# A graph network on one core: the segmented softmax with its running maximum, mask and exponents rearranged between VectorE and ScalarE

## The diff under test

The mask no longer marks the start of a segment but its last edge, and is stored as LAST. The scan takes the maximum with the new score first and adds the mask behind it, so that r holds, at each edge, the maximum as the next edge has to see it. One difference d = score - r(previous) then serves both exponents: the rescaling factor is exp(-relu(d)), the weight exp(-relu(-d)). DVE makes d alone; ScalarE makes the two Relu parts into a tile `gap` and waits for them, before one Exp with scale -1.

```diff
-            nc.vector.tensor_scalar(st[:, :], keep[:, :], -1.0, BIG, ALU.add, ALU.mult)
+            nc.vector.tensor_scalar(st[:, :], en[:, :], -1.0, BIG, ALU.add, ALU.mult)
...
-        start = [m.sb(f"start{k}", [P, CH]) for k in slots]
+        ends = [m.sb(f"ends{k}", [P, CH]) for k in slots]
...
-        ed = [m.sb(f"ed{k}", [P, 2, CH]) for k in slots]
+        ed = [m.sb(f"ed{k}", [P, CH]) for k in slots]
+        gap = m.sb("gap", [P, 2, CH])
         ex = [m.sb(f"ex{k}", [P, 2, CH]) for k in slots]
-        rp = m.sb("rp", [P, CH])
...
-            ch3, ch4 = Chain(dve, S["ch3"], 3), Chain(dve, S["ch4"], 1)
+            ch3, ch4 = Chain(dve, S["ch3"], 2), Chain(dve, S["ch4"], 1)
...
             def maximum(n, k, q, old):
                 ch3.at(n)
                 dve.wait_ge(S["s"], n + 1)
-                dve.wait_ge(s_start[k], 16 * (q + 1))
+                dve.wait_ge(s_ends[k], 16 * (q + 1))
                 if old:
                     dve.wait_ge(S["ex"], n - SL + 1)
-                sc = bS[:, :]
                 ch3(v.tensor_copy(r[k][:, 0:1], r[(k - 1) % SL][:, CH:CH + 1]))
-                ch3(v.tensor_tensor_scan(r[k][:, 1:CH + 1], start[k][:, :], sc, r[k][:, 0:1], ALU.add, ALU.max))
-                v.tensor_tensor(ed[k][:, 1, :], sc, r[k][:, 1:CH + 1], ALU.subtract)
-                ch3(v.tensor_tensor(rp[:, :], r[k][:, 0:CH], start[k][:, :], ALU.add))
-                v.tensor_tensor(ed[k][:, 0, :], rp[:, :], r[k][:, 1:CH + 1], ALU.subtract).then_inc(S["ed"], 1)
+                ch3(v.tensor_tensor_scan(r[k][:, 1:CH + 1], bS[:, :], ends[k][:, :], r[k][:, 0:1], ALU.max, ALU.add))
+                v.tensor_tensor(ed[k][:, :], bS[:, :], r[k][:, 0:CH], ALU.subtract).then_inc(S["ed"], 1)
                 ch3.done()
...
-                f(ex[k][:, :, :], ed[k][:, :, :], ACT.Exp).then_inc(S["ex"], 1)
+                f(gap[:, 0, :], ed[k][:, :], ACT.Relu)
+                f(gap[:, 1, :], ed[k][:, :], ACT.Relu, scale=-1.0).then_inc(S["gap"], 1)
+                act.wait_ge(S["gap"], n + 1)
+                f(ex[k][:, :, :], gap[:, :, :], ACT.Exp, scale=-1.0).then_inc(S["ex"], 1)
```

More of the change, by code:

```diff
@@ L445, in _ @@
             n = 0
-            for dram, sbt in ((T["SCAT"], scat), (T["POS"], pos), (T["START"], st),
+            for dram, sbt in ((T["SCAT"], scat), (T["POS"], pos), (T["LAST"], st),
                               (T["KEEP"], keep), (T["ENDM"], en), (T["ET"], etf)):
@@ L684, in gat_block @@
         bT, bT2, bZ, bX, bS, bD, bO = (m.ps(f"bank{b}", [P, CH]) for b in range(7))
-        s_g, s_xb, s_ext, s_start, s_st, s_xst = (m.sems(x, SL) for x in "g xb ext start st xst".split())
+        s_g, s_xb, s_ext, s_ends, s_st, s_xst = (m.sems(x, SL) for x in "g xb ext start st xst".split())
         s_ps = m.sem("ps")
-        names = "ln hn hT h z zs zt xl s ed ex den rec sum o div oE turn pturn spturn clear chz ch1 ch3 ch4 tail at"
+        names = "gap ln hn hT h z zs zt xl s ed ex den rec sum o div oE turn pturn spturn clear chz ch1 ch3 ch4 tail at"
         S = {n: m.sem(n) for n in names.split()}
@@ L709, in extras, with segment_ends @@
                 sp.dma_start(ext[k][:, :], src).then_inc(s_ext[k], 16)
-            def starts(n, k, q, old):
+            def segment_ends(n, k, q, old):
                 if old:
                     hold(sp, S["spturn"], (S["ed"], n - SL + 1))
-                sp.dma_start(start[k][:, :], line(T["START"], n, P)).then_inc(s_start[k], 16)
+                sp.dma_start(ends[k][:, :], line(T["LAST"], n, P)).then_inc(s_ends[k], 16)
             def keep_rows(n, k, q, old):
@@ L725, in _ @@
             if tag == "a":
-                flow(sp, [(1, extras), (1, starts), (2, keep_rows), (3, keep_kinds)], slots=SL)
+                flow(sp, [(1, extras), (1, segment_ends), (2, keep_rows), (3, keep_kinds)], slots=SL)
                 for k in slots:
@@ L730, in _ @@
                 sp.dma_start(by_chunk(T["PSRC"]), C["at"][:, 0, :].rearrange("p (n j) -> p n j", j=J)).then_inc(s_ps, 16)
-                flow(sp, [(1, extras), (1, starts)], slots=SL)
+                flow(sp, [(1, extras), (1, segment_ends)], slots=SL)
                 sp.wait_ge(s_ps, 16)
             else:
-                flow(sp, [(0, stored), (1, extras), (1, starts)], slots=SL)
+                flow(sp, [(0, stored), (1, extras), (1, segment_ends)], slots=SL)
         @block.gpsimd
@@ L2156, in program @@
         table(name, [EP], I32)
-    for name in ("START", "KEEP", "ENDM", "ET"):
+    for name in ("LAST", "KEEP", "ENDM", "ET"):
         table(name, [EP])
```

## What the kernel has to compute

```python
z = leaky_relu(xl[src] + xr[dst] + e, 0.2)
score = einsum('ehc,hc->eh', z, att)
m = segment_max(score, dst)
a = exp(score - m[dst])
denom = segment_sum(a, dst)
alpha = a / (denom[dst] + 1e-16)
out = segment_sum(xl[src] * alpha[..., None], dst)
```

## Baseline

| what | before |
|---|---|
| median of 3 runs | 8365.99 us (8365.75 to 8370.68) |
| the profiled execution | 8374.92 us, span 8373.1 us |
| DVE busy | 6610.6 us (79%) |
| GpSimd busy | 4583.4 us (55%) |
| TensorE busy | 4254.0 us (51%) |
| ScalarE busy | 2829.8 us (34%) |

### Profiler output for the unedited kernel

One profiled execution on the slowest core, in us unless ns is written; L12 is line 12 of the kernel. 1 busy time (PEld: TensorE's weight loads), 2 busy tenths in 40 slices (PEclk: granted clock), 3 DMA queues, 4 the chain that ended last, 5 costly groups with the idle time before them and its releaser, 6 DMA issues. The chain is left out here.

```text
span 8373.1 us, 89552 instructions
## 1 busy us (share of the span) xinstructions
PE 4254.0 (51%) x12288; PEld 2298.4 (27%) x12288; DVE 6610.6 (79%) x20600; ACT 2829.8 (34%) x6861; POOL 4583.4 (55%) x4361
## 2 busy tenths in 40 slices
PE   0004666664666667773008898788766666200000
PEld 0001222222333336662004457433222222100000
DVE  5866999996777778887889998788799999877432
ACT  0003444442222225554450001255444444356300
POOL 2777666664777756555770000365376666123477
PEclk9997665666777775555559995688755555555555
DMA  5003343344333321115990005677544444323232
GB/s 165 1 3 68 84 85 84 82 85 69 80 82 81 81 63 38 37 38 86 121 115 6 4 18 152 131 142 144 114 106 101 103 103 101 97 96 111 84 94 89
DMA packets 859596, 699.78 MB, mean 84 GB/s; under 512 B 535535, under 2 KB 697484, under 8 KB 857962
## 3 DMA queue, kind: packets, MB, share of 16 engines
q1 hardware_dynamic: 502846, 390.65, 17.5%
q0 software_dynamic: 137984, 138.92, 15.0%
q10 hardware_dynamic: 218600, 168.62, 6.2%
HBM read 503.90 MB, written 227.24 MB: 87 GB/s over the span
## 5 line engine op out<-in xcount | busy, mean ns | idle before, releaser
L747 POOL DMA_INDIRECT a_xg<-t_XL,c_at x784 | 823.9, 1051 | 404.3 <-issue 228.2
L747 POOL DMA_INDIRECT b_xg<-t_H,c_at x784 | 844.2, 1077 | 349.5 <-issue 235.0
L747 POOL DMA_INDIRECT g_xg<-t_D,c_at x784 | 804.2, 1026 | 419.3 <-issue 207.6
L1714 POOL DMA_INDIRECT f_dg<-t_D,c_at x392 | 375.4, 958 | 1182.8 <-POOLq L175 962.1
L1062 POOL DMA_INDIRECT t_RANK<-m_place,m_at x392 | 384.5, 981 | 344.8 <-DMA m_place<-t_POS 245.3
L403 POOL DMA_INDIRECT t_XL<-su_pos,su_scatx x392 | 405.0, 1033 | 243.8 <-DMA t_XL<-in_nodes 124.7
L1247 POOL DMA_INDIRECT l_d<-t_D,l_ix x392 | 395.5, 1009 | 180.6 <-issue 122.3
L2130 POOL DMA_INDIRECT out<-o_y,o_ix x392 | 390.3, 996 | 150.0 <-issue 139.9
L2009 POOL TENSOR_TENSOR n_x<-n_x,c_c 128x1280 f32<-128x1280 f32 (+1 forms) x40 | 158.5, 3965 | 497.5 <-DVE n_y L2039 310.9
L992 PE MATMUL g_bank<-g_zt,c_att3r 64*128 64x512 f32 x196 | 200.0, 1122 | 401.8 <-DVE g_zt L792 401.8
L992 PE MATMUL a_bank<-a_zt,c_att1r 128*128 128x512 f32 x196 | 200.4, 1126 | 332.1 <-DVE a_zt L792 332.1
(11 more groups left out here) (423 smaller groups left out, 14754.1 us busy)
## 6 DMA issues: line engine op xcount, KB each, us to landing
a_start<-t_START SPq DMA_DIRECT2D x98, 256.0 KB, 4.1
t_XSD<-a_xg SPq DMA_DIRECT2D x98, 256.0 KB, 4.3
t_H<-a_oE ACTq DMA_DIRECT2D x98, 256.0 KB, 2.3
b_start<-t_START SPq DMA_DIRECT2D x98, 256.0 KB
l_xb<-t_XSD SPq DMA_DIRECT2D x49, 512.0 KB
f_rl<-t_REL SPq DMA_DIRECT2D x49, 512.0 KB
g_xb<-t_XSD SPq DMA_DIRECT2D x98, 256.0 KB
g_start<-t_START SPq DMA_DIRECT2D x98, 256.0 KB
```

The costliest lines, as they stand in the source:

```text
L747: nc.gpsimd.indirect_dma_start(xg[k][:, j, i, :], None, table, bass.IndirectOffsetOnAxis(ap=C["at"][:, i, n * J + j:n * J + j + 1], axis=0 ...
L1714: nc.gpsimd.indirect_dma_start(dg[k][:, u, j, :], None, T["D2"], bass.IndirectOffsetOnAxis(ap=C["at"][:, 0, (2 * n + u) * J + j:(2 * n + u ...
```

## Timing with the edit

The edit saved 2.8% of the run time.

The changed kernel takes 8134.59 us (median of 8 runs, 8125.13 to 8148.18), beside 8369.1 us for the kernel before in the same runs (8365.75 to 8372.56). The ratio is 0.9721, with a 95% interval of 0.971 to 0.9732: 234.5 us less, faster. The range of the forecast held it.

What follows compares the result with a forecast made beforehand. The prediction took DVE to carry most of the work in all three layers, with the second waiting behind ScalarE's exponents. Its terms gave 8366 - 118 - 98 = 8150 us; it predicted 8155 us, range 8070 to 8265.

Steps and rivals of the forecast that it cites:

- The size of what DVE lost: In each chunk of all layers, two 128x512 operations (681 and 692 ns) leave DVE, with gaps about 1.4 us.
- First layer, forecast 98 us: First layer's DVE saving: 1.0 of 1.4 us a chunk arrives, since the loop through TensorE's projection has 0.63 us slack.
- Third layer, forecast 118 us: Third layer's DVE saving: 1.2 of 1.4 us a chunk arrives, as GpSimd comes near its own limit.
- Second layer, forecast 0 us: Second layer: 1.4 us saved is paid back by 1.2 us of Relu and the self-wait; 0, give or take 20 us.
- The strongest way to slower: Second layer's granted clock drops from 0.74 to 0.63, stretching its loop about 1 us a chunk; about 8460 us, slower 0.02.

## Review

### Why the prediction was right, and where its terms were off

The change takes two of DVE's three 128x512 operations behind the scan of the running maximum away and gives ScalarE two Relu passes. It was forecast to take the kernel from 8366 to 8155 us; it took 8134.6 us, a ratio of 0.9721 (0.971 to 0.9732). The terms of the forecast add up to 8150 us, and it gave no reason for the 5 us more.

**The main cause is DVE's busy time in the first and the third layer.** Those layers shortened by 96.8 and 123.6 us, 220 of the 241 us by which the profiled span fell. With two operations of like size put back on DVE, but behind the point where ScalarE takes over, the kernel stood at 0.9949 of the time before and the two layers had lost 75 and 114 us of their gain again. That the difference reaches ScalarE sooner was left as it is in that run (2.04 us after the start of the scan, 3.36 before the change), so it is not what made these layers faster.

**The size of what DVE lost** was forecast as 1.4 us a chunk, the sum of two durations and their gaps. By the distances between starts it was 1.33 us: the two last 0.68 and 0.69 us, and DVE's records overlap, with the next independent operation 0.61 us after the start of one of 0.69. The term was a little too large.

**First layer, forecast 98 us, measured 96.8.** The forecast held 0.4 us a chunk back, because the leaky ReLU had only 0.63 us of slack behind the loop through the transposes, the projection and ScalarE's copy. That mechanism was shown: DVE's idle time before the leaky ReLU grew from 9.0 to 34.0 us, and with the projection put ahead of the transposes on TensorE it fell to 10.3 us and the layer gained another 25.6 us. The forecast also said which chunks would hold back: those whose projection ran at the low clock. So it was. In 37 of 97 chunks the last two matmuls of the projection took 2.07 us instead of 1.12, and DVE waited for ScalarE's copy in these 37 and in no other, about 0.66 us each without the last one, near the 0.70 that 1.33 us saved and 0.63 us of slack leave. The close match of the layer's number owes something to luck, as 1.33 - 0.26 us of new idle time leaves 1.07, not 1.00; the rest, 7 us over the layer, is only partly explained by small operations that took 3 us more.

**Third layer, forecast 118 us, measured 123.6.** The term held 0.2 us a chunk back for GpSimd coming near its limit. It did not bind: DVE's new idle time before the leaky ReLU was 1.3 us in the whole layer, and another 1.2 us before its product with the exponents. Together with 3 us more in small operations of the normalization that makes up the 5 us between the 129 us saved and the 123.6 that arrived. The trace shows how near it is, though. Before the change GpSimd's gathers waited 109.9 us for the stores of the normalized rows, which follow DVE's pace; afterwards 5.2 us. A further saving on DVE in this layer would probably meet the gathers; no run tried it.

**Second layer, forecast 0 us with 20 us either way, measured 18.1.** Here the projected features stand behind the exponents on ScalarE, and DVE waits for them. The forecast put the Relu passes at 1.2 us and added a self-wait. The trace has 1.18 us from the first Relu to the Exp in all, with 0.03 us of idle time for the self-wait, against 1.33 us saved ahead of them: 0.15 us a chunk, 15 us. The measured gain lies near the end of the 20 us that the forecast allowed, and this account of it is argued and not shown: TensorE, in the same loop, was also busy 15 us less, at a granted clock of 0.76 after 0.74, and no run separates the two. The Trainium skill, "ScalarE: Activation LUTs", section "What ACT_TABLE_LOAD costs", puts an ACTIVATE with immediate scale and bias at 186 ns + 0.833 ns for each element of a row, and says that back-to-back ones overlap by about 93 ns. By that, an estimate for one of 512 is 613 ns, with starts 0.52 us apart; the trace agrees nearly, with 613 ns for the second Relu and 630 for the first, and starts 0.54 us apart. With the Relu passes left out, and the softmax weights with them, the layer was 44 us shorter and the other two within 1.4 us of the same, so the passes cost something in this layer alone. It was not the whole 114 us that 1.18 us in 97 chunks come to, because ScalarE's wait for TensorE's projection grew from 68.7 to 134.8 us. The granted clock there was 0.78, which may have given a part of the 44.

**The strongest way to slower**, a lower granted clock in the second layer, did not come: the clock there went from 0.74 to 0.76, in the first from 0.63 to 0.61, in the third it stayed at 0.56.

The terms of the sum came to 216 us (98 and 118), the two profiled spans differ by 241. Of the 25 us between, 18 are the second layer, 6 the third, less 1 in the first, and 3 lie outside the three stretches. The medians differ by 234.5 us.

### What to carry to other kernels

Price a removed operation by the distance from its start to the next one's, layer by layer, and then look for the first wait that grows: here DVE gave 1.33 us a chunk, of which 1.00, 0.19 and 1.27 us arrived in the first, second and third layer. Work moved to an idle engine is free only where nothing on the critical loop is queued behind it: leaving the same two Relu passes out gave nothing in the first and third layer and 44 us in the second. When an engine is relieved, see whether the engine that feeds it does something less urgent first, since reordering TensorE's work alone returned another 25.6 us in the first layer.

### What the runs showed of the hardware

An activation that waits for the one before it on the same engine, behind a semaphore, cost little: 0.03 us of idle time (3.1 us in 98 chunks), and a start 0.64 us after that of the one before, where the second Relu, which waits for nothing, starts 0.54 us after the first. So 0.10 us in all. The scan with maximum first and addition behind it takes 1284 ns, the other order 1281, so the order of the two operations is free here.

With the projection put ahead of the transposes the first layer's granted TensorE clock was 0.59 where it had been 0.61, and the last two matmuls of the projection took 2.07 us in 77 chunks, where it had been 37. The layer was 25.6 us shorter even so, since DVE no longer waited for them but in 2 chunks.

One of the very small DVE operations of the first layer's normalization is slowed, and which one moves with the program: 128x8 operations that usually take 172 ns averaged 282 ns at line 626 before and 303 ns at line 625 after, while in the run with two more operations on DVE none in these two lines did. That is 10 to 13 us in the layer. A second one, smaller, was slowed beside it (207 ns at line 623 before, 212 ns at line 621 after, where 167 is usual). The cause stays open.
